# Attention layers of a four-layer graph network: VectorE's update of the short tile moved behind the second tile's low halves

### What is the reference?

```python
x = _layernorm(x + _L0_gnn_ref(x, adj, L0_gnn_W, L0_gnn_b))
x = _layernorm(x + _L1_gnn_ref(x, adj, W_Q, W_K, W_V))
#   scores = (H W_Q)(H W_K)^T * A * scale ; softmax(scores) @ (H W_V)
x = _layernorm(x + _L2_gnn_ref(x, adj, adj, Wq, bq, Wk, bk, Wv, bv))
#   a = q k^T * scale + A + A ; softmax(a) @ v
x = _layernorm(x + _L3_gnn_ref(x, adj, deg[..., None], W, b))
```

### What was edited?

For t=1 of both attention layers, the copy of the short tile's partial sums (and, in layer 1, the count of nonzeros of tile 2) stays at the head of the step, in a function of its own. The rest of the short tile's update runs in chunk 2, after the second low half and the maximum of chunk 1. Its normalising runs in chunk 4 in place of 3, and the flip of x in chunk 5 in place of 4. All other steps keep their order.

```diff
+                def take_parts(l=l):
+
+                    dve.wait_ge(used, l * TILES + 1)
+                    nc.vector.tensor_copy(upd[:, :], out_bank[0][:, :]).then_inc(parts_taken, 1)
+
...
                     if is_tail(tile_at(l, t)):
-                        nc.vector.tensor_copy(upd[:, :], acc).then_inc(parts_taken, 1)
-                        if l == 1:
-                            nonzero(t + 2, s)
+                        if not is_attention[l]:
+                            nc.vector.tensor_copy(upd[:, :], acc).then_inc(parts_taken, 1)
                         dve.wait_ge(parts_folded, l + 1)
...
                         for c in range(CHUNKS):
-                            if c == 0 and not first:
+                            second = isinstance(t, int) and t == 1
+                            if c == 0 and second:
+                                take_parts()
+                                if l == 1:
+                                    nonzero(2, 0)
+                            elif c == 0 and not first:
                                 update(t - 1, 1 - s)
...
                             if c == 1 and first:
                                 short_negmax()
+                            if second and c == 2:
+                                update(0, 0)
                             if not first:
-                                if c == 3:
+                                if c == (4 if second else 3):
                                     normalise(t - 1, 1 - s)
-                                if c == 4:
+                                if c == (5 if second else 4):
                                     flip_x(t - 1, 1 - s)
```

### Where does the old version spend its time?

The page is one execution under the profiler, slowest core; times in us unless marked ns, Lnnn a source line. Parts: engine busy times, 40 slices in busy tenths (PEclk is TensorE's granted clock), DMA queues, the critical chain, the costliest instruction groups (busy, mean ns, idle before and its releaser), DMA issues. The chain is left out here.

```text
span 2287.1 us, 33826 instructions
## 1 busy us (share of the span) xinstructions
PE 2238.6 (98%) x12843; PEld 1144.0 (50%) x12843; DVE 1407.3 (62%) x2667; ACT 555.1 (24%) x741; POOL 162.2 (7%) x292
## 2 busy tenths in 40 slices
PE   7989999999999999999999999999999999999998
PEld 4545555555545555555544544555555544444443
DVE  5886666654777676776675566666666667333332
ACT  3873333222222122112223221222122123200000
POOL 0001101110000000000000000000000000011110
PEclk8999999999999999999999999999999999999999
DMA  9747877860444444444442233444444336144342
GB/s 366 293 173 270 308 268 271 293 208 1 130 124 119 119 119 126 126 117 126 114 146 96 94 104 111 118 120 126 122 122 121 106 116 198 39 139 149 143 144 78
DMA packets 121699, 346.81 MB, mean 152 GB/s; under 512 B 22150, under 2 KB 55942, under 8 KB 103528
## 3 DMA queue, kind: packets, MB, share of 16 engines
q1 hardware_dynamic: 106552, 296.45, 40.3%
q0 software_dynamic: 14288, 47.66, 6.2%
q10 hardware_dynamic: 768, 1.44, 0.3%
HBM read 209.32 MB, written 78.49 MB: 126 GB/s over the span
## 5 line engine op out<-in xcount | busy, mean ns | idle before, releaser
L1011 PE MATMUL bank<-v,pT 128*128 128x512 f16 x5248 | 1160.0, 379 | 8.9 <-DVE pT L1506 8.5
L1011 PEld LDWEIGHTS bank<-v,pT 128*128 128x128 f16 x5248 | 511.3, 98 | 594.0 <-issue 12.8
L880 PE MATMUL bank<-xT,qT 128*128 128x512 f16 x3024 | 590.9, 354 | 0.0
L880 PEld LDWEIGHTS bank<-xT,qT 128*128 128x128 f16 x3024 | 279.5, 98 | 297.6 <-issue 2.4
L1154 ACT ACTIVATE pT<-columns 128x1408 f16<-128x1408 f32 x80 | 109.9, 1377 | 559.1 <-DMA columns<-blocks 559.1
L849 PE MATMUL bank<-w,xT 128*128 128x512 f16 x1056 | 231.4, 379 | 2.0 <-ACT v L1128 1.2
L1217 ACT ACTIVATE arow<-arow,negmax,const 128x2708 f32<-128x2708 f32 x42 | 111.0, 2644 | 363.5 <-DVE negmax L1657 192.2
L1436 DVE STREAM_TRANSPOSE blocks<-arow 128x2688 f32<-128x2688 f32 x40 | 119.1, 2978 | 120.6 <-ACT arow L1217 120.6
L849 PEld LDWEIGHTS bank<-w,xT 128*128 128x128 f16 x1056 | 102.5, 98 | 126.8 <-issue 5.8
L1639 DVE TENSOR_REDUCE cmax<-arow 128x1 f32<-128x512 f32 x252 | 151.5, 615 | 2.5
L1515 DVE SCALAR_TENSOR_TENSOR pT<-bank,ascale,pT 128x512 f16<-128x512 f32 x132 | 87.9, 678 | 93.0 <-ACT pT L1175 92.5
(11 more groups left out here) (225 smaller groups left out, 1374.5 us busy)
## 6 DMA issues: line engine op xcount, KB each, us to landing
arow<-in_adj SPq DMA_DIRECT2D x67, 1354.0 KB, 15.7
columns<-blocks SPq DMA_DIRECT2D x624, 88.0 KB, 2.1
turned_adjacency<-pT SPq DMA_DIRECT2D x22, 1376.0 KB, 6.1
pT<-turned_adjacency SPq DMA_DIRECT2D x22, 1376.0 KB, 5.8
x_rows<-xn POOLq DMA_DIRECT2D x66, 256.0 KB, 2.4
x_turned<-xt SPq DMA_DIRECT2D x264, 64.0 KB, 4.6
xr<-x_rows POOLq DMA_DIRECT2D x66, 256.0 KB, 3.1
blocks<-x_turned SPq DMA_DIRECT2D x46, 256.0 KB, 5.0
```

Source lines behind the costliest of these rows:

```text
L880: last = nc.tensor.matmul(b[:, 0:w], qT[:, s, qh, k, :], xT[:, xh, k, 512 * c:512 * c + w], start=(n == 0), stop=(n == 3 * KD - 1))
L1011: last = nc.tensor.matmul(out_bank[s][:, :], pT[:, s, ph * TILES + k, :], v16[:, k, vh, :], start=(k == 0 and ph + vh == 0), stop=(k == TI ...
```

### How fast was the old version?

| | before |
|---|---|
| time, median of 3 runs | 2291.08 us (2289.27 to 2291.81) |
| time of the profiled execution | 2288.69 us |
| its span | 2287.1 us |
| TensorE (PE) busy | 2238.6 us, 98% |
| VectorE (DVE) busy | 1407.3 us, 62% |
| ScalarE (ACT) busy | 555.1 us, 24% |
| granted TensorE clock, mean | 0.994 of full |
| sum's matmuls waiting for the last low half | 8.5 us in 5 waits, longest 2.9 |

### What was predicted before the run?

The prediction took TensorE to bound the kernel, busy 2238.6 of 2287.1 us, so only its gaps count. Its +3.0 us in layer 2 and +1.6 us in layer 1 made +4.6 us: 2295.7 us, range 2292.4 to 2297.6.

### Did it help?

New time over old: 1.0025, so close to no change.

| | before | after |
|---|---|---|
| median of 11 runs each | 2289.44 us | 2295.03 us |
| lowest to highest | 2287.33 to 2292.45 us | 2292.53 to 2296.54 us |
| ratio, 95% interval | | 1.0025 [1.0017, 1.0033] |
| span of the profiled execution | 2287.1 us | 2294.2 us |
| sums waiting for the last low half | 8.5 us in 5 waits | 11.1 us in 7 waits |

A forecast was written before the change was run, and what follows sets the result against it.

The forecast's parts named there:

- Nothing comes back at t=1: Attention layers, t=1: the sum's waits of 2.89 us (layer 2) and 1.41 us (layer 1) were expected to stay.
- The update delays the next flip by its whole length: Behind the low halves, the update was to start flip and transfers later by 3.0 us in layer 2, 2.3 in layer 1.
- Later normalising and flip of x cost nothing more: Both stay ahead of the same row maximum on VectorE, so moving them was to add no time.
- +1.6 us in layer 1, with 0.7 us of slack: Layer 1, sum at t=2: update of 2.3 us, less an estimated 0.7 us of slack, was to cost 1.6 us.
- +3.0 us in layer 2: Layer 2, sum at t=2, already waiting 0.83 us: it was to come later by the update's whole 3.0 us.
- From the late sum on all shifts together: TensorE, after the late sum: no later gap was to give the delay back.
- The way to the other side: VectorE, free 3 us sooner at t=1, removes both waits (4.3 us), ending at 2286.8 us; faster by over 0.2% had chance 0.05.

### Why was the prediction right, and which of its terms were off?

The main cause of the measured +5.6 us (ratio 1.0025 [1.0017, 1.0033]) is the place of the short tile's update. Behind the low halves it stands on VectorE's unbroken run to the row maximum, which starts the exponentials, the flip and the transfers for the next tile's sum. The flip came 2.95 us later in layer 2 and 2.29 us later in layer 1, the length of the update. With the update ahead of the low halves and all else as changed, the kernel took 2288.22 us, ratio 0.9999 [0.9990, 1.0008]. The later flip does not reach the next sum whole, as the chain had slack, 1.83 us in layer 1. To what is left of it, 0.46 us there, the changed kernel adds 1.09 us by which its second half of the moved blocks came later; that part goes with a load of instruction code among the transfers.

- "Nothing comes back at t=1": right. I had argued that VectorE would only wait longer for ScalarE's first split. Its idle time grew from 2.78 to 7.40 us in layer 2 and from 2.30 to 4.48 us in layer 1, and the waits of the sums stayed at 2.97 us (2.89 before) and 1.43 us (1.41 before).
- "The update delays the next flip by its whole length": right. I had said 3.0 and 2.3 us; the flip came 2.95 and 2.29 us later after the start of the sum of t=1. Five more VectorE passes (3.09 us) put behind the update moved the flip by another 3.02 and 3.00 us.
- "Later normalising and flip of x cost nothing more": right: the kernel with only the update put ahead of the low halves keeps both and is as fast as before (ratio 0.9999).
- "+1.6 us in layer 1, with 0.7 us of slack": the sum from t=1 to t=2 grew by 1.55 us, but by two terms that I had wrong and that cancelled, which is luck. The slack was 1.83 us: before, ScalarE began to split the second half of the moved blocks at 628.74, and from there the chain needs 4.50 us, so the low halves were ready for a sum at 633.24, and the sum began at 635.07. My 0.7 us set out from the wait in layer 2, where flip and transfers took 1.3 us longer in that trace. Against this, the second half came 1.09 us later with the change (15.94 us after the flip, 14.85 before), which I had not in the sum. With the change in layer 1 alone it was 0.66 us (15.51), and the growth 1.11 us.
- "+3.0 us in layer 2": too high against the trace before, where the growth was 2.37 us, as that trace had itself a late second half (16.14 us). With layer 2 as before but layer 1 changed, and with the update put back ahead of the low halves, the second half came after 14.87 us and the sum did not wait at all, but the sums of t=1 took 15.40 and 15.66 us, and it was 31.64 and 31.89 us from sum to sum. Against these the changed kernel's 33.58 us is 1.7 to 1.9 us more. With the update put back, the chain had 1.95 us of slack there (8.16 us from the second split to the sum, where it needs 6.21), so 1.0 us of the 2.95 was left, and the changed kernel's second half came 0.7 us later (15.56 us after the flip, 14.87).
- "From the late sum on all shifts together": nearly. The next sums of layer 2 lay 6.8 us later than before at t=2 and at t=3, 6.6 us at t=4 and 6.8 us at t=6. At t=4 both have a wait of their own (1.84 us before, 1.60 us after).
- The predicted 2295.7 us came close to 2295.03 us also by luck, as it started from a median of three runs, 2291.08 us, that was 1.6 us above the later median of eleven. The difference was under-sized by 1 us: 4.6 predicted, 5.6 measured, within the interval of 3.9 to 7.6 us. How much of it a pair of traces shows depends on the execution compared with. Against the trace before, the two steps account for 3.9 us. Against the kernel with the update put back ahead of the low halves it is 5.8 us: 1.55 us in layer 1, and in layer 2 4.28 us between the sums of t=1 and t=18 (523.21 us against 518.93; 520.83 before). A wait at t=4 makes 1.8 us of those 4.28; the changed kernel and the trace before had one, this kernel had none.

The way to the other side that I had named, that VectorE, free sooner at t=1, would have the low halves done sooner, did not come: only its idle time grew. Another cause, that TensorE's clock fell at the sum of t=1 in layer 2 (15.32 us with the change, 13.97 us in the trace before), is out too: with the update put back ahead of the low halves that sum was slow as well, 15.66 us, and the kernel lost nothing. The Trainium skill (Perfetto Trace Analysis, Optimization Strategies) advises, when TensorE waits, to work on the engines that block the critical path; by these traces that path is the run of VectorE from the low halves to the row maximum, and its idle time ahead of the low halves is not on it.

### What carries over to other kernels?

An engine that is 61% busy has stretches without any slack: here five added passes, 3.1 us in all, once in each of the two layers, between the low halves and the row maximum that the next chain waits for, cost some 7 us more (ratio 1.0055 [1.0043, 1.0067] against 1.0025 for the change alone). Before moving work out of the front of a wait, look at what the engine does until the wait ends: if it only stands idle longer, nothing was gained, and the work is paid for where it goes. A slack is to be taken from the same layer and the same step, and a transfer in it from more than one occurrence: it may have met other traffic the one time and not the other.

### What did the runs show of the hardware?

TensorE's clock fell after one of these waits in some executions and not in others. In the trace before, the sum of t=1 in layer 2 followed 2.89 us of idleness and ran at the full clock, 13.97 us. With the change it followed 2.97 us and took 15.32 us. Windows of the changed kernel, TensorE only (from:to us, length, busy, granted clock, DMA share, GB/s), ahead of the sum, in its first part, and behind:

```profile
1317.00:1320.70 3.70, 0.76 (x12) 0.92 0.18 71
1320.70:1324.00 3.30, 3.27 (x9) 0.58 0.00 0
1324.00:1327.00 3.00, 3.00 (x15) 1.00 0.00 0
```

The mean of 0.58 is mostly the lower of the two levels, 1.2 GHz, with nine recorded matmuls where 3.30 us of the kernel before hold sixteen; then 2.4 GHz again. With the change in layer 1 alone the same stretch, after the same 2.89 us as before, shows it too:

```profile
1319.20:1322.50 3.30, 3.25 (x9) 0.55 0.00 0
```

One execution each was profiled of six kernels: before, changed, changed in one layer (two), with the update put back ahead of the low halves, and with five more VectorE passes behind the update. The clock fell at this sum in five of the six. It did not fall in layer 1 behind 3.95 us of idleness, the wait with the five more passes (sum 13.97 us), nor behind any wait of 0.8 to 1.9 us; with the same passes it fell in layer 2 behind 5.30 us (sum 15.60 us). The Trainium skill (TensorE: Matmul & The Clock Gate, Part 1) says that idleness halves the clock, and that the number of slow matmuls at a kernel's start varies from run to run; the traces agree as far as the same gap of 2.89 us had both outcomes. What it costs depends on the next wait. In the changed kernel it is 1.35 us of a step that VectorE's chain ends, and that chain runs on: with layer 2 unchanged the next flip came 8.86 us after the sum's start with the fall and without it. With layer 2 unchanged and no wait at t=2 the slow stretch shows in full, 31.64 us from sum to sum, where TensorE needs 30.2 to 30.5.

The second half of the moved blocks was late where a load of instruction code fell among the transfers. Six kernels with two attention layers each give twelve steps from t=1 to t=2. ScalarE began on the second half 14.85 to 14.87 us after the flip in five of the six steps without the moved update, after 16.14 us in the sixth, and after 15.48 to 16.02 us in all six with it. DMA traffic from the flip to that point, by queue (packets, MB, share of 16 engines); queue 8 carries what the profile counts as instructions. Layer 1 before:

```profile
q1 hardware_dynamic: 781, 1.58, 46.0%
```

Layer 1 with the change:

```profile
q1 hardware_dynamic: 781, 1.58, 43.4%
q8 instruction: 1, 0.02, 0.6%
```

In all seven late steps one such packet of 16 KB, 0.9 to 1.5 us long, began between 8.8 and 13.3 us after the flip, while the blocks were being moved. In four of the five others there was none, and in the fifth it began 14.64 us after the flip, 0.2 us before the second half was taken up. Packets of 0.92 to 1.24 us went with 0.6 to 0.7 us of lateness, those of 1.41 to 1.46 us with 1.1 to 1.3 us. In layer 1 the packet came 24.43 to 24.46 us after the start of the sum of t=1 in the three kernels with the update moved there, and 28.35 to 28.54 us in the three without, behind the transfers. So the moved update also brought its second half together with a code load, which adds 0.6 to 1.2 us to each layer's chain. That the two shared a DMA engine is not in these views and was not tested by a run of its own; it is inferred from the twelve steps.

At t=4 of layer 2 a wait of 1.84 us stood before, 1.60 us with the change and 1.46 us with the change in layer 2 alone, and none in the other three. Those three executions with the wait had a 16 KB packet of code 14.5 to 14.6 us after the flip, and the second half was taken up after 17.0 to 17.4 us; in the other three the packet came 15.0 us after the flip and the second half was taken up after 15.4 to 15.5 us. They are also the three in which the sum of t=2 had waited and then ran at the full clock. Whether the change has a part in that wait stays open.
